# Splitting cross attention's weights in halves over nine double steps instead of whole over four

## What was changed

`split_turn` numbers three sequences: sequence 1 is turn 0, sequence 31 (the last of self attention) is turn 1, and sequence 32 (the seam, the first of cross attention) is turn 2. Three tables say in which turn and at which p an engine handles which half of which weight. All high halves are on ScalarE, the query weight's low halves on VectorE, the other low halves on GpSimd. TensorE's waits for the cross weights count two parts.

```diff
-def second(b, stage):
-    return isinstance(b, int) and b == 1 and stage == SELF
+def split_turn(b, part, stage):
+    if isinstance(b, int) and b == 1:
+        return 0
+    if part == LAST and stage == SELF:
+        return 1
+    return 2 if part == SEAM else None

+CROSS_HIGH = {(0, 0): ("wq", 0), (0, 2): ("wk", 0), (0, 4): ("wk", 1), (0, 6): ("wv", 0),
+              (1, 0): ("wq", 1), (1, 2): ("wv", 1), (1, 4): ("wo", 0), (2, 0): ("wo", 1)}
+CROSS_LOW_DVE = {(0, 4): ("wq", 0), (1, 4): ("wq", 1)}
+CROSS_LOW_POOL = {(0, 4): ("wk", 0), (0, 6): ("wk", 1), (1, 0): ("wv", 0), (1, 4): ("wv", 1),
+                  (2, 0): ("wo", 0), (2, 4): ("wo", 1)}
+LOW_PARTS = (1, 2)

+    def half(self, w, i):
+        start = WEIGHTS.index(w) * W_COLS + i * (W_COLS // 2)
+        return slice(start, start + W_COLS // 2)
+    def split_high_half(self, act, w, i):
+        act.wait_ge(self.loaded[w], self.count(w))
+        c = self.half(w, i)
+        act.activation(self.w_hi[:, c], self.w_raw[:, c], ACT.Copy,
+                       scale=SCALE if w == "wq" else 1.0).then_inc(self.hi_ready[w], 1)
+    def split_low_half(self, eng, w, i):
+        eng.wait_ge(self.hi_ready[w], i + 1)
+        c = self.half(w, i)
...
+            eng.tensor_tensor(self.w_lo[:, c], self.w_raw[:, c], self.w_hi[:, c].bitcast(F32),
+                              ALU.subtract).then_inc(self.lo_ready[w], 1)

 # GpSimd, in step(), ahead of low_h at p == 6
-                if second(b, stage) and p == 4:
-                    weights[CROSS].split_low(pool, "wk")
-                if part == LAST and stage == SELF and p == 4:
-                    weights[CROSS].split_low(pool, "wo")
+                if (split_turn(b, part, stage), p) in CROSS_LOW_POOL:
+                    weights[CROSS].split_low_half(pool, *CROSS_LOW_POOL[split_turn(b, part, stage), p])
 # ScalarE, at the end of step()
-                if second(b, stage) and p in (0, 2):
-                    weights[CROSS].split_high(act, WEIGHTS[p // 2])
-                if part == LAST and stage == SELF and p in (0, 2):
-                    weights[CROSS].split_high(act, WEIGHTS[2 + p // 2])
+                if (split_turn(b, part, stage), p) in CROSS_HIGH:
+                    weights[CROSS].split_high_half(act, *CROSS_HIGH[split_turn(b, part, stage), p])
 # VectorE, at the end of step()
-                if second(b, stage) and p == 4:
-                    weights[CROSS].split_low(nc.vector, "wq")
-                if part == LAST and stage == SELF and p == 4:
-                    weights[CROSS].split_low(nc.vector, "wv")
+                if (split_turn(b, part, stage), p) in CROSS_LOW_DVE:
+                    weights[CROSS].split_low_half(nc.vector, *CROSS_LOW_DVE[split_turn(b, part, stage), p])
 # TensorE, project_v, project_qk (wq, wk) and project_out
-                    pe.wait_ge(weights[stage].lo_ready["wv"], 1)
+                    pe.wait_ge(weights[stage].lo_ready["wv"], LOW_PARTS[stage])
```

More of the change, by code:

```diff
@@ L168, in split_high @@
                        scale=SCALE if w == "wq" else 1.0).then_inc(self.hi_ready[w], 1)
+    def half(self, w, i):
[9 more added lines that the diff above has]
+        c = self.half(w, i)
+        if w == "wq":
+            eng.scalar_tensor_tensor(self.w_lo[:, c], self.w_raw[:, c], SCALE, self.w_hi[:, c].bitcast(F32),
+                                     ALU.mult, ALU.subtract).then_inc(self.lo_ready[w], 1)
+        else:
+            eng.tensor_tensor(self.w_lo[:, c], self.w_raw[:, c], self.w_hi[:, c].bitcast(F32),
+                              ALU.subtract).then_inc(self.lo_ready[w], 1)
     def split_low(self, eng, w):
@@ L932, in project_qk @@
                 if part in (FIRST, SEAM) and p == 0:
-                    pe.wait_ge(weights[stage].lo_ready["wq"], 1)
+                    pe.wait_ge(weights[stage].lo_ready["wq"], LOW_PARTS[stage])
                 project_pair(ps_qk[:, 0:SEQ], p, stage, True, "wq", b + 1 if p == 0 else None)
                 if part in (FIRST, SEAM) and p == 0:
-                    pe.wait_ge(weights[stage].lo_ready["wk"], 1)
+                    pe.wait_ge(weights[stage].lo_ready["wk"], LOW_PARTS[stage])
                 first = stage == CROSS and p == 0
@@ L982, in project_out @@
                 if q == 0:
-                    pe.wait_ge(weights[stage].lo_ready["wo"], 1)
+                    pe.wait_ge(weights[stage].lo_ready["wo"], LOW_PARTS[stage])
                 pe.wait_ge(o_ready, PAIRS // 2 * b + (p - PROJECTED) // 2 + 1)
```

## What the kernel has to compute

```python
def _attn(x, ctx, Wq, Wk, Wv, Wo, bo):      # 16 heads of 64
    q, k, v = x @ Wq, ctx @ Wk, ctx @ Wv    # split in heads
    attn = softmax(einsum('bihd,bjhd->bhij', q, k) * 64 ** -0.5)
    return einsum('bhij,bjhd->bihd', attn, v) @ Wo + bo

# x: 32 sequences x 256 x 256, context: 32 x 256 x 192, all f32
h = _ln(x, g1, be1); x = _attn(h, h,       Wq1, Wk1, Wv1, Wo1, bo1) + x
h = _ln(x, g2, be2); x = _attn(h, context, Wq2, Wk2, Wv2, Wo2, bo2) + x
h = _ln(x, g3, be3); a, gate = split(h @ Wp + bp)
x = a * gelu(gate) @ W2 + b2 + x
```

## Where the time went without the edit

| | |
|---|---|
| time, median of 3 runs | 3017.26 us (3015.1 to 3019.78) |
| profiled execution, its own time | 3011.38 us |
| its span | 3009.6 us |
| mean granted TensorE clock | 0.995 |
| busy: TensorE matmul | 2946.9 us, 98% |
| busy: VectorE | 2272.5 us, 76% |
| busy: ScalarE | 1851.5 us, 62% |
| busy: GpSimd | 1427.6 us, 47% |

### Its profile

The page is one execution under the profiler, slowest core; times in us unless marked ns, Lnnn a source line. Parts: engine busy times, 40 slices in busy tenths (PEclk is TensorE's granted clock), DMA queues, the critical chain, the costliest instruction groups (busy, mean ns, idle before and its releaser), DMA issues. The chain is left out here.

```text
span 3009.6 us, 75831 instructions
## 1 busy us (share of the span) xinstructions
PE 2946.9 (98%) x25480; PEld 2577.1 (86%) x25480; DVE 2272.5 (76%) x3346; ACT 1851.5 (62%) x5618; POOL 1427.6 (47%) x976
## 2 busy tenths in 40 slices
PE   7999999999999999999999999999999979999999
PEld 6888888888888888788888888888888868888888
DVE  5777777777777777788888888888888856566664
ACT  6666666666666666667777777777777742322322
POOL 4555555555555555555555555555555531111110
PEclk9999999999999999999999999999999989999999
DMA  8788888888888877788888888888888851111211
GB/s 241 223 244 243 246 244 243 245 243 245 244 243 244 245 244 239 244 264 259 257 258 257 253 257 256 257 256 255 255 257 257 249 154 56 56 63 63 69 56 36
DMA packets 475244, 640.80 MB, mean 213 GB/s; under 512 B 58944, under 2 KB 405952, under 8 KB 474944
## 3 DMA queue, kind: packets, MB, share of 16 engines
q1 hardware_dynamic: 473824, 639.96, 70.4%
q10 hardware_dynamic: 1376, 0.27, 0.1%
HBM read 338.57 MB, written 301.47 MB: 213 GB/s over the span
## 5 line engine op out<-in xcount | busy, mean ns | idle before, releaser
L602 POOL TENSOR_TENSOR at_probs<-at_probs,at_row_inv 128x1024 f32<-128x1024 f32 x512 | 969.6, 1894 | 1049.6 <-DVE at_row_inv L807 1049.6
L653 ACT ACTIVATE at_probs<-at_ps_s,at_neg_max 128x256 f32<-128x256 f32 x2048 | 940.5, 474 | 177.7 <-DVE at_neg_max L780 153.9
L780 DVE TENSOR_REDUCE at_neg_max<-at_ps_s 128x4 f32<-128x1024 f32 x512 | 624.4, 1220 | 195.9 <-PE at_ps_s L955 192.1
L799 DVE STREAM_TRANSPOSE at_blocks<-at_probs 128x1024 f32<-128x1024 f32 x512 | 630.0, 1231 | 2.0 <-POOL at_probs L602 1.7
L974 PE MATMUL at_ps_o<-at_probs_t,at_v 128*64 128x256 f32 x4096 | 501.5, 387 | 2.6 <-DMA at_probs_t<-at_turns 2.3
L706 ACT ACTIVATE at_qk_hi<-at_ps_qk 128x512 fp32r<-128x512 f32 x512 | 305.8, 597 | 303.9 <-PE at_ps_s L955 184.3
L887 PE MATMUL at_ps_qk<-at_h_hi,w_hi 128*128 128x256 f32 x1536 | 428.4, 302 | 12.5 <-ACT at_h_hi L676 5.0
L653 ACT ACTIVATION_READ_ACCUMULATOR at_probs<-at_ps_s,at_neg_max 128x1 f32 x2048 | 423.1, 207 | 0.0
L974 PEld LDWEIGHTS at_ps_o<-at_probs_t,at_v 128*64 128x64 f32 x4096 | 272.3, 137 | 149.9 <-issue 5.5
L887 PE MATMUL at_ps_qk<-at_h_hi,w_lo 128*128 128x256 f32 x1536 | 397.3, 281 | 0.0
L887 PEld LDWEIGHTS at_ps_qk<-at_h_hi,w_hi 128*128 128x128 f32 x1536 | 290.1, 189 | 118.2 <-issue 105.6
(11 more groups left out here) (107 smaller groups left out, 6615.2 us busy)
## 6 DMA issues: line engine op xcount, KB each, us to landing
at_turns<-at_blocks SPq DMA_DIRECT2D x2048, 128.0 KB, 2.5
at_probs_t<-at_turns SPq DMA_DIRECT2D x512, 512.0 KB, 4.5
at_xt<-in_x SPq DMA_DIRECT2D x32, 256.0 KB, 5.5
at_xres<-in_x SPq DMA_DIRECT2D x32, 256.0 KB, 3.5
after_self_attention<-at_yout SPq DMA_DIRECT2D x32, 256.0 KB, 2.6
at_xt<-after_self_attention SPq DMA_DIRECT2D x32, 256.0 KB, 5.5
at_xres<-after_self_attention SPq DMA_DIRECT2D x32, 256.0 KB, 3.7
after_cross_attention<-at_yout SPq DMA_DIRECT2D x32, 256.0 KB, 2.6
```

What stands on the lines that cost most here:

```text
L602: pool.tensor_tensor(tile, tile, scale, ALU.mult).then_inc(probs_ready, 1)
L653: last = act.activation(probs[:, slot % 2, h, t], scores[:, slot % 2, h, t], ACT.Exp, bias=neg_max[:, slot % 2, i:i + 1], accum_out=row_su ...
L780: nc.vector.tensor_reduce(neg_max[:, slot].rearrange("p (h t) -> p h t", h=2), scores[:, slot], AX_X, ALU.max, negate=True).then_inc(neg_m ...
L799: nc.vector.transpose(blocks[:, slot].rearrange("p (j a q) -> p a j q", j=QUADS, q=QUAD), probs[:, slot].rearrange("p h t (k j q) -> p (h ...
```

## Forecast, written ahead of the run

TensorE was taken to bound the attention part. Splits costing about 15.3 us, less 0.7 us of remaining waits and 1.9 us of new wait, gave 12.7 us saved; less 1 us for small waits, 3005.5 us, range 3001.5 to 3011.

## On the chip

About level: a run takes 0.39% less time than it did.

| | before | changed |
|---|---|---|
| time, median of 6 runs | 3017.52 us (3013.43 to 3020.48) | 3004.94 us (3004.18 to 3006.24) |
| ratio, 95% interval | | 0.9961, 0.995 to 0.9971 |
| profiled execution / its span | 3011.38 / 3009.6 us | 3004.63 / 3002.8 us |
| TensorE / VectorE / ScalarE / GpSimd busy | 2946.9 / 2272.5 / 1851.5 / 1427.6 us | 2948.3 / 2266.5 / 1852.1 / 1432.5 us |

12.6 us faster by the medians.

What follows compares the result with a forecast made beforehand.

Steps and rivals of the forecast that it cites:

- The two low parts ran one after the other: Before, VectorE's low part started 1.2 us after GpSimd's and ended only about 2.1 us after GpSimd's end at 85.60 us.
- The waits of 3.6 us shrink to 0.35 us each: TensorE's two long waits for o_lo: halves end VectorE's work 3.25 us earlier, leaving 0.35 us twice, 0.7 us together.
- The four waits of 0.75 us behind ScalarE's whole copies go: TensorE's short o_lo waits follow 1.93 us copies, of which about 1.15 us is free; halves take about 1.0 us.
- Eight high halves on ScalarE cost nothing: In the cross-weight splits, each ScalarE half should take about 1.0 us and cost nothing, though there are eight.
- The half in front of h_lo costs 1.9 us, once: Sequence 1's last double step: GpSimd's half of about 2.3 us, with 0.4 us free, adds about 1.9 us of wait.
- The feared growth of such delays to 4 us: Last step's h_lo and seam's GpSimd chain each delay TensorE about 4 us, clock falls again, ending near 3018 us.
- 1 us for small waits in steps that had none: An allowance of 1 us taken off the saving for small waits in steps that had none before.
- The low clock costs 1.8 and 3.4 us: After each 3.6 us wait TensorE's clock falls: 20 us at 0.91, 10 us at 0.66; afterwards it should stay up.

## Review

### Why the prediction was right, and which term was not

The forecast was 3005.5 us (3001.5 to 3011) and the kernel took 3004.94 us, against 3017.52 us before. **The main cause: before, VectorE's low part of a weight started 1.2 us behind GpSimd's, and almost all of its work came after GpSimd's end.** VectorE's operation took 5.5 us instead of 2.28 us, held up the low half of the attention output (o_lo), and TensorE stood idle for 3.6 us, twice, with its clock at the lower of its two levels (1.2 instead of 2.4 GHz) for a while behind each. With the two engines' low parts merely put in different double steps, everything else left whole, the kernel took 3005.66 us, a ratio to before of 0.9961 as with the whole change. So it was less the halving of the low parts that mattered than how long VectorE was held.

Step by step:

- *The two low parts ran one after the other.* Right. Alone, VectorE's operation took 2.28 us in sequence 31, and 2.29 us three times in the trace before, where self attention's weights are split at 9 to 19 us; in the pair it ended 2.15 us after GpSimd's. With halves, VectorE's operation (2.27 us) ended 1.08 us after GpSimd's. The Trainium skill (SBUF — State Buffer, "SBUF: two separate sides") says that a VectorE operation with two SBUF inputs and a GpSimd operation that reads SBUF share one port pair by "an exclusive lock, not a bandwidth split", and that whichever starts first holds it for its whole instruction. These traces agree: 3.35 of VectorE's 5.50 us passed before GpSimd's operation ended, and the 2.15 us behind it are nearly the 2.28 us of the operation alone.
- *The waits of 3.6 us shrink to 0.35 us each.* Right: 0.36 us each. Leaving the low parts whole and paired and halving only the high parts kept both at 3.6 us, and that kernel took 3013.58 us.
- *The four waits of 0.75 us behind ScalarE's whole copies go.* Right: none is left in the two stretches, and they were 2.9 us together in the trace before. With only the high parts halved the kernel was 2.9 us faster than before, and with only them left whole 2.4 us slower than the change, but neither is a price of the four waits alone: a wait of 1.2 to 1.5 us at the first matmul of cross attention went and came with them (below), and in the second kernel only three of the four came back.
- *Eight high halves on ScalarE cost nothing.* Seven of them show no wait behind them. The one in sequence 32, the first of cross attention, ran just ahead of the high half of the attention output (o_hi), which VectorE needs for o_lo:

```profile
1234.56 1.07 ACT L189 ACTIVATE w_hi<-w_raw 128x1024 fp32r<-128x1024 f32 x1
1235.51 0.61 ACT L729 ACTIVATE at_o_hi<-at_ps_o 128x512 fp32r<-128x512 f32 x1
...
1236.15 0.69 DVE L840 TENSOR_TENSOR at_o_lo<-at_ps_o,at_o_hi 128x512 fp32r<-128x512 f32 x1 [1.26 <-ACT at_o_hi L729]
...
1236.89 0.39 PE L1015 MATMUL at_ps_y<-w_hi,at_o_hi 128*128 128x256 f32 x1 [0.25 <-DVE at_o_lo L840]
```

- *The half in front of h_lo costs 1.9 us, once.* Nearly right: 1.56 us. TensorE waited that long for the low half of the normalised input (h_lo). With h_lo computed ahead of the half the wait vanished, and the kernel took 3002.43 us. The feared growth of such delays to 4 us did not come.
- *1 us for small waits in steps that had none.* About right, by the table below. In the 183 matmuls behind the long wait of sequence 31 both kernels with a high half in sequence 32 take 1.3 us more than those without one, besides the wait of 0.25 us above. Two matmuls right behind that half are late by 0.4 and 0.3 us, this wait included; where the rest is lost is not shown.
- *The low clock costs 1.8 and 3.4 us.* This is the term that was mis-sized. In the change TensorE's granted clock stays at 1.00 through both stretches, as forecast. But what the low clock had cost is less than the windows suggest. All seven traces have the same 25480 matmuls in the same order, so the time between the same two of them can be compared. The table has it from the first matmul behind the long wait, with the waits of 0.15 us and more behind it taken off:

| us, from the matmul behind the long wait | to | before | before, second execution | only high parts halved | all whole, low parts in different double steps | only low parts halved | changed | changed, h_lo ahead of the half |
|---|---|---|---|---|---|---|---|---|
| sequence 1 | 188 matmuls later | 21.6 | 22.7 | 22.1 | 20.3 | 20.8 | 20.8 | 20.9 |
| of it at the low level | | 3.3 | 5.9 | 3.4 | 0 | 0 | 0 | 0 |
| sequence 31 | 183 matmuls later | 22.5 | 21.5 | 21.5 | 20.4 | 20.4 | 21.7 | 21.7 |
| of it at the low level | | 5.7 | 3.4 | 3.4 | 0 | 0 | 0 | 0 |

Against the columns without low clock and without a high half in sequence 32, the low clock cost the kernel before 0.7 to 1.3 us and then 2.1 us, 3.4 us together at most where 5.2 us had been forecast; 3.0 to 3.6 us in its second execution, and 2.2 to 2.8 us with only the high parts halved. Half the time at the low level would be 5.1, 5.1 and 3.4 us. The forecast multiplied the clock deficit of whole windows; part of the low time lay inside the waits, and TensorE need not have been the limit in all of the rest. By the Trainium skill (TensorE: Matmul & The Clock Gate, "Terms") the penalty is about the throttled time times the missing share of the clock, half of it here; these traces show less, 2.8 to 3.4 us of 5.1 us in the first.
- *What the forecast did not have.* A wait at the first matmul of cross attention is gone as well. In the trace before:

```profile
1236.71 0.36 PE L887 MATMUL at_ps_qk<-at_h_hi,w_hi 128*128 128x256 f32 x1 [1.46 <-issue]
```

It was 0.9 us in the second execution of before and 1.2 us in both other kernels that leave the output weight's high part whole in sequence 31, and it is absent from all three that halve it. What TensorE waited for there is not shown.

The traces add up. Up to sequence 63 the changed kernel is 10.0 us ahead. The waits in the two stretches fell from 11.6 to 2.6 us; those for a DMA around 1250 to 1300 us grew from 2.3 to 3.3 us, which is within what they vary by over the seven traces (2.3 to 3.6 us). That is 8.0 us net; about 3 us for the clock and 1.3 us lost in sequence 32 make it 9.8 us.

So the mechanism was right, and the closeness of the number is in part luck: the clock term was some 2 us too large, a wait of 1.5 us was not in the sum, and a part of the 12.6 us shows in no trace. The interval of the ratio allows about 9 to 15 us between the medians. The traces are 6.8 us apart: both profiled executions of the kernel before (3011.38 and 3012.95 us) lie 4 to 6 us below its median of about 3017 us, while that of the changed kernel (3004.63 us) lies at its median. For 3.2 us of the missing 5.8 us there is a place: from sequence 63 to the end the first trace of before took 627.1 us, and the other six took 629.9 to 631.3 us. The difference lies at the change to the feed-forward part, where between the same two matmuls near 2400 and 2500 us that trace took 100.0 us and the others 102.6 to 103.5 us, and where its clock was low for the shortest time (mean 0.91 from 2400 to 2500 us, against 0.85 to 0.90). The change does not touch that part, and all five other kernels and the second execution of before are alike there, so this is luck of one execution and not a loss by the change. That the clock makes the difference is not shown: the other six do not follow their clocks (102.6 us at 0.86 and 103.0 us at 0.90).

The rest of the way up to the median stays open. The kernel before and the one with only the high parts halved, which keep the long waits, vary by 6.8 and 5.9 us over 23 and 10 runs. The kernels without long waits vary by 2.1 us over 6 runs (the change), 2.6 us over 5 (low parts whole, in different double steps), 3.4 us over 4 (the change with h_lo ahead of the half) and 4.6 us over 7 (only low parts halved). A low clock that lasts longer in some executions would fit: it was seen at 3.4 and at 6.9 us behind the same wait. But the mean clock of the runs does not follow their times, and none of the slower ones left a trace.

### What to carry to other kernels

Before cutting a long operation of VectorE into pieces, compare its duration with that of the same operation elsewhere in the trace: 5.5 us against 2.3 us said that it was held up by its neighbour, and moving one operation of each pair to another double step was worth as much as nine double steps of halves. The halves also brought costs of their own, 1.6 us ahead of h_lo and 1.3 us in sequence 32. An inserted operation costs what it exceeds the slack of the work right behind it on its engine, so put it behind the operation that has 0.4 us to spare, not in front. Price a drop of the clock by the time between the same two TensorE operations in two traces, with the waits taken off, not by the window's mean clock, and ask whether the profiled execution is a typical one before trusting a difference of two spans.

### What the runs showed of the hardware

- VectorE's subtraction of two SBUF operands (128x2048 f32) took 2.28 us alone and 5.5 us when GpSimd's 4.6 us one had started 1.2 us earlier; GpSimd's was hardly touched (4.58 us, against 4.62 us alone).
- A VectorE half beside GpSimd's (128x1024, 2.27 us) took as long as a whole one alone (2.28 us).
- TensorE's clock fell to 1.2 GHz at each idle time of 3.6 us, six times in three traces, and after none of 1.6 us or less in the two stretches, nor after those of 1.6 to 2.2 us for a DMA around 1270 to 1285 us. But the idle time alone does not decide it: at the start, behind the same idle time of 1.87 us at 34 us, the clock fell for 3.4 us in one trace (that of the change with h_lo ahead of the half) and stayed at 1.00 in the other six.
- Behind the same wait it stayed low for 3.4 us in one execution and 6.8 us in another, in no fixed order. The Trainium skill (TensorE: Matmul & The Clock Gate, "What's actually happening") calls the slow phase at a kernel's start "run-variable"; the two executions of the same kernel show the like in its middle.
- A stretch of 3.4 us of matmuls at the low level cost 0.7 to 1.8 us, and one of 5.7 to 5.9 us about 2 us.
